# Graph layer with 16 relations, then an expert FFN: gather transformed rows from a table, or gather plain rows and transform the sums

## Chip, cores and metric

The kernel runs on one core of a Trainium2 chip. The metric is the device time of one execution in microseconds; the value used is the median of several timed runs.

## What is computed

3125 nodes have 256 features each. Every node row is normalised, transformed by the matrix of the edge's relation (16 matrices of 256 x 256), weighted, and summed at the edge's destination; 53125 edges are sorted by destination. After a residual a second normalisation and a feed-forward part of two chosen experts (256 to 512 to 256) follow. Cut to what matters here:

```python
transformed = jnp.einsum('ni,rio->rno', layernorm(x), weight)     # 16 relations
msg = transformed[rel_type, src] * norm                           # 53125 edges
x1 = x + jax.ops.segment_sum(msg, dst, num_segments=3125)         # dst is sorted
xf = layernorm(x1)
# routing from the mean of xf: two of 8 experts for all tokens, weights top_w
h = gelu(einsum('nd,edf->enf', xf, W1) + b1)
y = einsum('enf,efd->end', h, W2) + b2
out = x1 + layernorm(sum_e(top_w[e] * y[e]) + xf) * gamma + beta
```

## The kernel before

It is written engine by engine, with semaphores by hand; each engine's order is the order of its program text. There are 25 node tiles of 128 rows, features lie as 256 columns or as two halves of 128 (`KH`), and edges as 104 chunks of 512 (four tiles of 128).

*Stage 1, the table (tile_a, L1084).* For each node tile: DVE's `stats` (L672) and `norm` (L679), two transposes on PE, a split into a rounded and a remaining part (`hi_part` L496, `lo_part` L686), then 8 column groups of 512 times two halves times three products (`split_product`, L1072) with all 16 matrices. ACT and DVE copy the results out of PSUM, SP writes them to the table in HBM: 50000 rows of 1 KB, one for each node and relation. Before that the 16 matrices are loaded and split by ACT, DVE and POOL (L512, L703, L353). The edge lists are loaded and turned into columns in the middle of this stage (`to_columns`, L1105).

*Stage 2, the gather (L400).* Each of 104 chunks has four indirect DMAs on POOL (L395), each fetching 128 rows of the table at src x 16 + relation. ACT copies the indices of a chunk into place (`place_indices`, L548). DVE's `weigh` (L801) makes a 128 x 64 selection matrix per tile: 64 destination nodes from the chunk's first one on, holding the edge weight. PE's `sum_chunks` (L1129) multiplies rows and selection in plain fp32, and DVE's `add_chunk` (L810) adds the 64-node window into `acc` in SBUF. Three iterations of four chunks later, the messages of a node tile are staged (L556), transposed, added to x (`add_messages`, L840), normalised (`reciprocal_root` L822, `normalise` L851) and transposed back into `acc` (`keep`, L561). All engines run loops of 26 iterations here.

*Stage 3, routing and FFN (from L942).* The mean over nodes, a softmax chain, loads of the two experts, and 13 groups of 256 tokens through `ffn1` and `ffn2` in split products. The expert weights `w1_all` are loaded by SP half-way through the gather (L281).

For edge lists that don't fit the windows there is a general branch (`If(general)`), which these inputs don't take.

Of the kernel before, what the change touches and what calls it, by code (L numbers as in the profile page):

```python
# [13 lines left out]
P = 128  # L14
# [10 lines left out]
TROW = N_RELS * D  # L25
NCG = TROW // 512

CHUNK = 512
NCH = -(-N_EDGES // CHUNK)
CT = CHUNK // P  # L30
TAIL = N_EDGES - (NCH - 1) * CHUNK
SLOTS = 4
WIN = 64
NO_NODE = 1 << 20
FBW = 400
NFB = -(-NT * P // FBW)
NIT = NCH // SLOTS
LAG = 3
# [6 lines left out]
ACOLS = NG * TG  # L45
NEWTON = 11
assert NT % 2 == 1 and NCH % SLOTS == 0 and NG == 13


def gnn_ffn(nc, x_in, src_in, dst_in, rel_in, norm_in, w_in, wr_in, br_in, w1_in, b1_in, w2_in, b2_in,  # L50
            gamma_in, beta_in, out):

    table = nc.dram_tensor("table", [NT * P * N_RELS, D], F32, kind="Internal").ap()
    table_tiles = table.rearrange("(t p r) d -> t p (r d)", p=P, r=N_RELS)

    ctx = ExitStack()
    with ctx:
# [17 lines left out]

        x = sb("x", [P, NT, D])
        acc = sb("acc", [P, KH, ACOLS])
        ident = sb("ident", [P, P])
        minus_half = sb("minus_half", [P, 2])
        eps = sb("eps", [P, 2])  # L80
        gamma = sb("gamma", [P, D])
        beta = sb("beta", [P, D])
        wr = sb("wr", [P, KH, N_EXPERTS])
        b1t = sb("b1t", [P, N_EXPERTS * NF])
        b1s = sb("b1s", [P, NQ])
        stat = sb("stat", [P, 2, 6])
        mv1 = sb("mv1", [P, 2, 2])
        var_eps = sb("var_eps", [P, 2])
        rstd1 = sb("rstd1", [P, NT])
        mv2 = sb("mv2", [P, 2])  # L90
        root = sb("root", [P, 3])
        thr_i = sb("thr_i", [NCH, 2], I32)
        thr = sb("thr", [NCH, 2])
        mv3 = sb("mv3", [P, 2, 2, 2])
        rstd3 = sb("rstd3", [P, 2 * NG])
        pair_root = sb("pair_root", [P, 2, 2])

        iota_i = sb("iota_i", [P, WIN], I32)
        iota = sb("iota", [P, WIN])
        idx_col = sb("idx_col", [P, NCH, CT], I32)  # L100
        norm_col = sb("norm_col", [P, NCH, CT])
        idx_now = sb("idx_now", [P, SLOTS, CT], I32)
        w0_row = sb("w0_row", [1, NCH + 1], I32)

        xn = sb("xn", [P, D])
        ht_hi = sb("ht_hi", [P, 2, D], F32R)
        ht_lo = sb("ht_lo", [P, 2, D], F32R)
        acc_stage = sb("acc_stage", [P, D])
        xs_hi = sb("xs_hi", [P, 2, KH, TG], F32R)
        xs_lo = sb("xs_lo", [P, 2, KH, TG], F32R)  # L110
        r_g = region(4 * 4 * TG)
        g = at("g", [P, 2, 2, TG], F32, r_g)
        pair_stage = at("pair_stage", [P, 2, D], F32, r_g)
        pair_xn = at("pair_xn", [P, 2, D], F32, r_g + 8 * D)


        r_big = region(65536)
        w_hi = at("w_hi", [P, NCG, KH, 512], F32R, r_big)
        w_lo = at("w_lo", [P, NCG, KH, 512], F32R, r_big + 32768)
        w1_hi = at("w1_hi", [P, TOP_K, KH, D_FF], F32R, r_big)  # L120
        w1_lo = at("w1_lo", [P, TOP_K, KH, D_FF], F32R, r_big + 8192)
        w2_hi = at("w2_hi", [P, NQ, D], F32R, r_big + 16384)
        w2_lo = at("w2_lo", [P, NQ, D], F32R, r_big + 24576)
        w1_all = at("w1_all", [P, N_EXPERTS, KH, D_FF], F32, r_big + 32768)
        g_hi = at("g_hi", [P, 2, NQ, TG], F32R, r_big + 32768)
        g_lo = at("g_lo", [P, 2, NQ, TG], F32R, r_big + 49152)
        r_cols = region(4096)
        rel_pos = at("rel_pos", [P, NCH, CT], F32, r_cols)
        dst_col = at("dst_col", [P, NCH, CT], F32, r_cols + 1664)
        z = at("z", [P, 2, 2, D], F32, r_cols)  # L130
        r_sel = region(4096)
        sel = at("sel", [P, SLOTS, CT, WIN], F32, r_sel)
        o = at("o", [P, 2, 2, D], F32, r_sel)
        r_stage = region(32768)
        w_raw = at("w_raw", [P, NCG, KH, 512], F32, r_stage)
        t_stage = at("t_stage", [P, 2, TROW], F32, r_stage)
        xl = at("xl", [P, 2 * NG, D], F32, r_stage)
        fb_iota = at("fb_iota", [P, NFB, FBW], F32, r_stage + 1600)
        fb_sel = at("fb_sel", [P, CT, FBW], F32, r_stage + 1600 + 12800)
        fb_norm = at("fb_norm", [P, NCH, CT], F32, r_stage + 1600 + 12800 + 6400)  # L140
        r_gather = region(16384)
        gath = at("gath", [P, SLOTS, CT, D], F32, r_gather)
        src_rows = at("src_rows", [NCH, CHUNK], I32, r_gather)
        rel_rows = at("rel_rows", [NCH, CHUNK], I32, r_gather + 2048)
        dst_rows = at("dst_rows", [NCH, CHUNK], I32, r_gather + 4096)
        norm_rows = at("norm_rows", [NCH, CHUNK], F32, r_gather + 6144)
        srcf_rows = at("srcf_rows", [NCH, CHUNK], F32, r_gather + 8192)
        idxf_rows = at("idxf_rows", [NCH, CHUNK], F32, r_gather + 10240)
        dstf_rows = at("dstf_rows", [NCH, CHUNK], F32, r_gather + 12288)
        relf_rows = at("relf_rows", [NCH, CHUNK], F32, r_gather + 14336)  # L150
        w2_raw = at("w2_raw", [P, NQ, D], F32, r_gather)
        b1_rows = sb("b1_rows", [N_EXPERTS * NF, P])
        w0_rows = sb("w0_rows", [NCH, 2])
        ones = sb("ones", [P, P])
# [1098 lines left out]
```

## Time and profile before

| | us |
|---|---|
| median of three timed runs (1011.73 to 1014.35) | 1013.36 |
| span of the profiled execution | 1121.8 |
| span from the start to 299.7: table | 299.7 |
| 299.7 to 930.0: gather | 630.3 |
| 930.0 to 943.0: last two node tiles | 13.0 |
| 943.0 to the end: routing and FFN | 178.8 |

| engine | busy us | share of the span |
|---|---|---|
| PE | 833.9 | 74% |
| DVE | 443.6 | 40% |
| ACT | 211.7 | 19% |
| POOL | 528.6 | 47% |

The profiled execution is a separate one; of it the span from its first to its last instruction is known. Stage limits are those of the table of stages. PE is the matmul engine, PEld its weight loads, DVE the vector engine, ACT the scalar engine, POOL the engine that issues indirect DMAs, SP the one that issues the others. PEclk is the clock that TensorE was granted, as a share of 2.4 GHz. A busy share is an average over stages, so it is read stage by stage.

### The profile page before, as it was taken

The numbers are of one execution on the slowest core, as the hardware profiler recorded it, in microseconds if no ns is written. First come the engines' busy times: TensorE is split into PE (matmuls) and PEld (weight loads), VectorE is DVE, ScalarE is ACT, GpSimd is POOL, SyncE is SP. The second block draws the span as 40 slices with busy tenths as digits, with TensorE's granted clock in tenths as the row PEclk, the third lists the DMA queues.
The fourth block names the chain that finished last, engine by engine and source line by source line (L and its number), as shares of the span: only waits on it lengthen the run. The fifth ranks groups of instructions, "written<-read, shape, count | busy, mean of one in ns | idle before, by whom it ended". The sixth has DMA issues, their size and how long they took to land.

```text
span 1121.8 us, 15257 instructions
## 1 busy us (share of the span) xinstructions
PE 833.9 (74%) x4269; PEld 759.4 (68%) x4269; DVE 443.6 (40%) x1284; ACT 211.7 (19%) x564; POOL 528.6 (47%) x583
## 2 busy tenths in 40 slices
PE   6999999999656566745666665656666575999994
PEld 5888888887556556645566565656665475899994
DVE  5333333334411232322333222433323244687884
ACT  4222222222100010000001000000100002745542
POOL 5000200002266566565656566665666661466653
PEclk9999999999855555555555555555555555999997
DMA  8644445353433222232222632222232321000000
GB/s 286 243 196 178 206 169 215 159 218 156 178 90 94 89 79 89 84 91 87 83 85 84 234 90 88 84 84 84 84 89 85 95 82 54 1 22 25 19 28 22
DMA packets 39259, 124.16 MB, mean 111 GB/s; under 512 B 8222, under 2 KB 19886, under 8 KB 36170
## 3 DMA queue, kind: packets, MB, share of 16 engines
q0 software_dynamic: 19968, 54.55, 16.3%
q1 hardware_dynamic: 19274, 69.41, 15.9%
q8 instruction: 7, 0.11, 0.0%
q14 instruction: 10, 0.08, 0.0%
HBM read 68.30 MB, written 55.63 MB: 110 GB/s over the span
## 4 chain that ended last, share of the span: by engine, by line
PE 47%; another core or an unknown queue 19%; issue 13%; DVE 10%; DVEq 7%; DMA 1%; ACT 1%; POOL 1%; SPq 0%; ACTq 0%; POOLq 0%
PE bank L1074 13%; PE bank L1076 12%; PE bank L1075 12%; PE bank L1136 9%; DVE sel L805 4%; DVEq L810 3%; DVEq L829 1%; DVEq L805 1%; PE bank L1081 1%; DVE acc L814 1%; DVE root L835 1%; DVE root L836 1%; DVE x L843 1%; DVE root L834 0%
## 5 line engine op out<-in xcount | busy, mean ns | idle before, releaser
L395 POOL DMA_INDIRECT gath<-table,idx_now x416 | 393.9, 947 | 257.8 <-issue 232.1
L1136 PE MATMUL bank<-sel,gath 128*128 128x64 f32 x1664 | 367.5, 421 | 54.9 <-issue 27.2
L1136 PEld LDWEIGHTS bank<-sel,gath 128*128 128x128 f32 x1664 | 359.7, 332 | 69.3 <-issue 60.4
L814 DVE TENSOR_TENSOR acc<-acc,bank 128x128 f32 x104 | 30.0, 289 | 362.6 <-remote 276.4
L1074 PE MATMUL bank<-w_hi,ht_lo 128*128 128x512 f32 x400 | 159.8, 399 | 2.0 <-DVE ht_lo L688 2.0
L1076 PE MATMUL bank<-w_hi,ht_hi 128*128 128x512 f32 x400 | 157.6, 394 | 0.0
L1075 PE MATMUL bank<-w_lo,ht_hi 128*128 128x512 f32 x400 | 157.5, 394 | 0.0
L693 DVE COPY t_stage<-bank 128x512 f32<-128x512 f32 x100 | 69.1, 691 | 170.3 <-PE bank L1076 170.2
L1081 PE MATMUL bank<-ident,acc_stage 128*128 128x128 f32 x46 | 15.2, 434 | 152.9 <-ACT acc_stage L558 148.8
L343 POOL TENSOR_TENSOR var_eps<-mv,eps 128x1 f32<-128x1 f32 (+1 forms) x37 | 7.5, 204 | 256.1 <-DVE mv L677 223.8
L1081 PEld LDWEIGHTS bank<-ident,acc_stage 128*128 128x128 f32 x46 | 6.7, 204 | 156.5 <-issue 156.5
L805 DVE TENSOR_SCALAR sel<-iota,rel_pos,norm_col 128x64 f32<-128x64 f32 x416 | 100.9, 327 | 13.2 <-issue 13.2
L502 ACT ACTIVATE t_stage<-bank 128x512 f32<-128x512 f32 x100 | 59.8, 598 | 182.6 <-PE bank L1076 182.6
L1074 PEld LDWEIGHTS bank<-w_hi,ht_lo 128*128 128x128 f32 x400 | 76.1, 190 | 18.2 <-issue 2.4
L1076 PEld LDWEIGHTS bank<-w_hi,ht_hi 128*128 128x128 f32 x400 | 76.1, 190 | 16.2
L1075 PEld LDWEIGHTS bank<-w_lo,ht_hi 128*128 128x128 f32 x400 | 76.2, 191 | 15.2
L995 DVE TENSOR_TENSOR g_lo<-g,g_hi 128x512 fp32r<-128x512 f32 x52 | 68.3, 1347 | 31.5 <-ACT g_hi L653 31.4
L1074 PE MATMUL bank<-xs_hi,w_lo 128*128 128x256 f32 x208 | 61.6, 296 | 3.8 <-ACT g L647 2.6
L558 ACT ACTIVATE acc_stage<-acc 128x256 f32 (+1 forms) x23 | 9.6, 416 | 272.2 <-DVE acc L814 213.1
L1081 PE MATMUL bank<-ident,xn 128*128 128x128 f32 x96 | 24.6, 349 | 48.5 <-DVE xn L857 34.2
L1075 PE MATMUL bank<-xs_lo,w_hi 128*128 128x256 f32 x208 | 60.1, 289 | 0.0
L1076 PE MATMUL bank<-xs_hi,w_hi 128*128 128x256 f32 x208 | 60.1, 289 | 0.0
(157 smaller groups left out, 913.8 us busy)
## 6 DMA issues: line engine op xcount, KB each, us to landing
table<-t_stage SPq DMA_DIRECT2D x24, 2048.0 KB, 6.3
gath<-table,idx_now POOLq DMA_INDIRECT x416
w_raw<-in_L_gnn_weight_dram SPq DMA_DIRECT2D x16, 256.0 KB, 6.2
w_all<-in_L_ffn_W_dram SPq DMA_DIRECT2D x8, 512.0 KB
out_dram<-o SPq DMA_DIRECT2D x12, 256.0 KB, 2.1
x<-in_x_dram SPq DMA_DIRECT2D x1, 2560.0 KB
table<-t_stage SPq DMA_DIRECT2D x4, 512.0 KB, 3.1
w_raw<-in_L_ffn_W_dram SPq DMA_DIRECT2D x2, 512.0 KB, 4.3
```

The costliest lines, as they stand in the source:

```text
L395: nc.gpsimd.indirect_dma_start(out=gath[:, slot, j, :], out_offset=None, in_=table, in_offset=bass.IndirectOffsetOnAxis(ap=idx_now[:, slot ...
L502: nc.scalar.activation(t_stage[:, b, c * 512:(c + 1) * 512], bank[c % 4][:], ACT.Copy).then_inc(even_out, 1)
L693: nc.vector.tensor_copy(t_stage[:, b, c * 512:(c + 1) * 512], bank[c % 4][:]).then_inc(odd_out, 1)
L805: last = nc.vector.tensor_scalar(sel[:, k, j, :], iota[:], rel_pos[:, c, j], norm_col[:, c, j], ALU.is_equal, ALU.mult)
L810: w0 = dve.value_load(w0_row[0:1, bass.ds(i * SLOTS + k, 1)], min_val=0, max_val=N_NODES - 1)
L814: nc.vector.tensor_tensor(window, window, bank[6 + k % 2][:, 0:KH * WIN].rearrange("p (h w) -> p h w", h=KH), ALU.add).then_inc(acc_added, 1)
L995: V.tensor_tensor(g_lo[:, b, 2 * u:2 * u + 2, :], g[:, u % 2, :, :], g_hi[:, b, 2 * u:2 * u + 2, :].bitcast(F32), ALU.subtract).then_inc(g ...
L1074: mm(out_ap, a_lo, b_hi, start=first, stop=False)
L1075: mm(out_ap, a_hi, b_lo, start=False, stop=False)
L1076: return mm(out_ap, a_hi, b_hi, start=False, stop=last)
L1081: last = nc.tensor.transpose(bank_ap[:, h * P:(h + 1) * P], src[:, h * P:(h + 1) * P], ident[:])
L1136: last = mm(bank[6 + k % 2][:, h * WIN:(h + 1) * WIN], gath[:, k, j, h * P:(h + 1) * P], sel[:, k, j, :], start=j == 0, stop=j == CT - 1)
```

## The change

The table of transformed rows goes. The normalised node rows themselves (3125 x 256) are written to HBM and gathered by `src`; the relation matrices are applied after the sum, as matrices are linear.

- *Prologue.* x is loaded in five groups; DVE takes the statistics, DVE and ACT (7 of 25 tiles) scale, SP stores the rows. POOL and DVE make a key per edge, relation x 28 + (node - first node of the chunk). The matrices are loaded whole, unsplit, in fp32, behind the stores on SP's queue.
- *Gather and sums.* Edges lie in 416 tiles of 128; three tiles make a chunk (139 of them), 11 chunks a super chunk (13). Each tile is one indirect DMA into one of 8 buffers, issued once the tile 8 before it has been used. ACT scales the rows by the edge weight and rounds them (`high_part`), DVE makes the remaining part (`low_part`) and a one-hot selection (`select`): 16 relations x 28 nodes (448 columns) for the first tile of a chunk, 16 x 16 (256) for the two others. PE adds both parts into PSUM, two halves each (`sum_tile`), so that a chunk ends as sums per node and relation. ACT copies 27 of 28 node columns of each relation into `agg`, and DVE adds the first, which the chunk before may share (`keep_chunk`, `join_chunk`).
- *Relation products.* While super chunk s is gathered, PE multiplies the sums of s - 1 by the 16 matrices: 64 fp32 calls of 264 columns (184 in the last super chunk), spread over tiles 3 to 30 of 33 (`transform`). `keep_messages` and `join_messages` copy the result into `acc`.
- *Node tiles* are then added to x, normalised and transposed back two at a time, in super chunk s + 2 (`messages_up`, `add_messages`, `reciprocal_root`, `normalise`, `tokens_down`, `transpose_back`).
- *Loops* of the gather stage are written out: no loop is left there.
- *Moved:* `w1_all` and the b1 rows are loaded after super chunk 11's products; gamma and beta after w1's low parts. DVE waits for both of w2's low parts before its FFN steps. FFN and routing are otherwise the same.

The core of the diff (names of the old stage removed, declarations and the general branch left out):

```diff
+NTL = -(-N_EDGES // P)
+CT = 3
+SC = 11
+WIN = 16
+LO = (0, 4, 12)
+CW = 28
+SELW = N_RELS * CW
+TSEL = N_RELS * WIN
+NW = 264
+NW_LAST = 184
+GS, HS = 8, 4
+TSTART, TEND = 3, 31
+EVAC_LAG = 1
...
+def transform_done(t):
+    s, i = divmod(t, SC * CT)
+    last = min(TEND, NTL - s * SC * CT)
+    return 0 if s == 0 or i < TSTART else min(64, -(-64 * (i - TSTART + 1) // (last - TSTART)))
...
+            for i in range(5):
+                store_h(i)
+            for q in range(4):
                 for kh in range(KH):
+                    sp.dma_start(w[:, 4 * q:4 * q + 4, kh, :],
+                                 w_in[4 * q:4 * q + 4, kh * P:(kh + 1) * P, :].rearrange("r p o -> p r o")
+                                 ).then_inc(w_got, 16)
...
+                for t in range(NTL):
+                    if t >= GS:
+                        pool.wait_ge(glo_ready, t - GS + 1)
+                    V.indirect_dma_start(out=gath[:, t % GS, :], out_offset=None, in_=table,
+                                         in_offset=bass.IndirectOffsetOnAxis(ap=idx_col[:, t:t + 1], axis=0)
+                                         ).then_inc(gathered[t % GS], 16)
...
+            def high_part(t):
+                act.wait_ge(gathered[t % GS], 16 * (t // GS + 1))
+                if t >= HS:
+                    act.wait_ge(tile_summed, t - HS + 1)
+                A.activation(ghi[:, t % HS, :], gath[:, t % GS, :], ACT.Copy, scale=norm_col[:, t:t + 1]
+                             ).then_inc(ghi_ready, 1)
...
+            def keep_chunk(c, off):
+                s, i = divmod(c, SC)
+                act.wait_ge(tile_summed, c * CT + chunk_tiles(c))
...
+                    A.activation(agg[s % 2][:, :, :, bass.ds(off + 1, CW - 1)], chunk_window(c % 2, 1, CW), ACT.Copy
+                                 ).then_inc(agg_copied, 1)
...
+            def low_part(t):
+                dve.wait_ge(ghi_ready, t + 1)
+                V.scalar_tensor_tensor(out=glo[:, t % HS, :], in0=gath[:, t % GS, :], scalar=norm_col[:, t:t + 1],
+                                       in1=ghi[:, t % HS, :].bitcast(F32), op0=ALU.mult, op1=ALU.subtract
+                                       ).then_inc(glo_ready, 1)
+
+            def select(t):
+                if t >= CT:
+                    dve.wait_ge(tile_summed, t - CT + 1)
+                j = t % CT
+                if j == 0:
+                    V.tensor_scalar(sel_first[:], iota[:], key_col[:, t:t + 1], None, ALU.is_equal)
+                else:
+                    V.tensor_scalar(sel_next[:, j - 1, :].rearrange("p (r n) -> p r n", n=WIN),
+                                    iota[:].rearrange("p (r n) -> p r n", n=CW)[:, :, LO[j]:LO[j] + WIN],
+                                    key_col[:, t:t + 1], None, ALU.is_equal)
...
+            def sum_tile(t):
+                c, j = divmod(t, CT)
+                b, k = c % 2, t % HS
+                pe.wait_ge(glo_ready, t + 1)
+                if j == 0 and c >= 2:
+                    pe.wait_ge(agg_copied, c - 1)
+                    pe.wait_ge(agg_joined, c - 2 - (c - 2) // SC)
...
+                    if j == 0:
+                        mm(chunk_window(b, 0, CW)[:, h], ghi[:, k, half], pick_all, start=True, stop=False)
+                    else:
+                        mm(at_[:, h], ghi[:, k, half], pick, start=False, stop=False)
+                    last = mm(at_[:, h], glo[:, k, half], pick, start=False, stop=end)
...
+                    ins = mm(bank[4 + h][:, 0:n], w[:, r, kh, h * P:(h + 1) * P], agg[s % 2][:, kh, r, 0:n],
+                             start=rest == 0, stop=rest == KH * N_RELS - 1)
...
+                for t in range(NTL):
+                    s, i = divmod(t, SC * CT)
+                    sum_tile(t)
+                    upto = transform_done(t)
+                    if upto:
+                        transform(s - 1, done, upto)
...
+                    if s >= 2 and i == 1:
+                        messages_up(s - 2, False)
+                    if s >= 2 and i == 10:
+                        tokens_down(s - 2)
+                transform(NS - 1, 0, 32)
+                messages_up(NS - 2, False)
+                transform(NS - 1, 32, 64)
```

ACT's order beside this: `high_part(t)` for every tile, the copy of a chunk after the high part of the next chunk's first tile, a message copy at tiles 18 and 0 of a super chunk, `transpose_back` at tile 11. DVE's order: `select(t)`, `low_part(t)` for every tile, `join_chunk` after the low part of the next chunk's first tile, message joins at tiles 19 and 0, `add_messages` at tile 2, the root at tiles 4 and 5, `normalise` at tile 7.

## Rows read from the trace of the kernel before

**Rows 1.** Table of stages: us, busy us (x instructions) per engine, PEclk, DMA, GB/s
```profile
0.00:299.70 299.70, 285.93 (x1271) 234.40 (x1271) 116.05 (x221) 80.43 (x141) 41.12 (x75) 0.99 0.51 204
299.70:930.00 630.30, 385.15 (x1730) 365.98 (x1730) 196.31 (x859) 47.50 (x234) 393.92 (x416) 0.50 0.31 93
930.00:943.00 13.00, 8.14 (x36) 7.16 (x36) 3.98 (x14) 3.24 (x17) 0.92 (x2) 0.50 0.01 2
960.80:1106.50 145.70, 144.88 (x1176) 142.96 (x1176) 112.75 (x159) 72.54 (x154) 82.74 (x82) 0.99 0.06 20
...
20.00:60.00 40.00, 40.00 (x179) 32.71 (x178) 14.52 (x31) 9.66 (x18) 5.47 (x13) 1.00 0.72 259
```

**Rows 2.** The gathers: group (busy, mean ns, idle before), then timeline (start, us)
```profile
L395 POOL DMA_INDIRECT gath<-table,idx_now x416 | 393.9, 947 | 257.8 <-issue 232.1 <-ACT idx_now L552 23.6 <-PE bank L1136 1.5
...
515.37 0.94 POOL L395 DMA_INDIRECT gath<-table,idx_now  x1 [3.99 <-issue]
516.62 0.95 POOL L395 DMA_INDIRECT gath<-table,idx_now  x1 [0.30 <-issue]
```

**Rows 3.** Sums of the gather stage: group, one burst in the timeline, its stretch
```profile
L1136 PE MATMUL bank<-sel,gath 128*128 128x64 f32 x1664 | 367.5, 421 | 54.9 <-issue 27.2 <-DMA gath<-table,idx_now 14.5 <-DVE acc L814 12.5
...
607.66 7.08 PE L1136 MATMUL bank<-sel,gath 128*128 128x64 f32 x32
...
606.90:621.90 15.00, 14.89 (x68) 14.34 (x68) 6.89 (x32) 1.52 (x9) 10.20 (x12) 0.50 0.29 87
```

**Rows 4.** Timeline of PE around an idle gap in the table stage
```profile
276.62 0.44 PE L1081 MATMUL bank<-ident,xn 128*128 128x128 f32 x2 [2.61 <-DVE xn L682]
...
278.36 0.63 PE L1076 MATMUL bank<-w_hi,ht_hi 128*128 128x512 f32 x1
278.78 0.63 PE L1074 MATMUL bank<-w_hi,ht_lo 128*128 128x512 f32 x1
...
282.87 0.39 PE L1075 MATMUL bank<-w_lo,ht_hi 128*128 128x512 f32 x1
283.10 0.40 PE L1076 MATMUL bank<-w_hi,ht_hi 128*128 128x512 f32 x1
```

**Rows 5.** Timeline of PE in the FFN: 256 columns, split parts and plain fp32
```profile
956.83 0.28 PE L1075 MATMUL bank<-xs_lo,w_hi 128*128 128x256 f32 x1
956.95 0.28 PE L1076 MATMUL bank<-xs_hi,w_hi 128*128 128x256 f32 x1
957.16 0.48 PE L1217 MATMUL bank<-b_pair,w_rows 1*128 1x256 f32 x1
...
957.16 1.12 PE L1217 MATMUL bank<-b_pair,w_rows 1*128 1x256 f32 x4
```

**Rows 6.** Groups of DVE and ACT of shapes near those of the change
```profile
L673 DVE BATCH_NORM_STATS2 stat<-x 128x6 f32 (+1 forms) x25 | 10.4, 416 | 3.4 <-DMA x<-in_x_dram 3.4
L857 DVE TENSOR_SCALAR xn<-x,mv,root 128x256 f32 x23 | 9.7, 423 | 7.7 <-issue 4.1 <-DVE root L836 3.5
L762 DVE TENSOR_SCALAR pos_rows<-dstf_rows,w_rows 104x512 f32<-104x512 f32 x1 | 0.5, 477 | 0.0
L766 DVE SCALAR_TENSOR_TENSOR miss_rows<-pos_rows,srcf_rows 104x512 f32<-104x512 f32 x1 | 0.7, 682 | 0.0
L814 DVE TENSOR_TENSOR acc<-acc,bank 128x128 f32 x104 | 30.0, 289 | 362.6 <-remote 276.4 <-PE bank L1136 43.4 <-issue 37.2
L502 ACT ACTIVATE t_stage<-bank 128x512 f32<-128x512 f32 x100 | 59.8, 598 | 182.6 <-PE bank L1076 182.6
L558 ACT ACTIVATE acc_stage<-acc 128x256 f32 (+1 forms) x23 | 9.6, 416 | 272.2 <-DVE acc L814 213.1 <-issue 59.1
```

**Rows 7.** Timeline of DVE and POOL at the split of w2
```profile
952.50 0.75 DVE L989 TENSOR_SCALAR w_raw<-w_raw,w_cols 128x1024 f32<-128x1024 f32 x1 [2.49 <-DMA w_raw<-in_L_ffn_W_dram]
...
954.43 2.41 POOL L459 TENSOR_TENSOR w_lo<-w_raw,w_hi 128x1024 fp32r<-128x1024 f32 x1 [10.20 <-ACT w_hi L636]
954.50 2.89 DVE L989 TENSOR_SCALAR w_raw<-w_raw,w_cols 128x1024 f32<-128x1024 f32 x1
```

**Rows 8.** Timeline between the last window add and the mean
```profile
936.10 0.29 DVE L814 TENSOR_TENSOR acc<-acc,bank 128x128 f32 x1 [3.03 <-PE bank L1136]
...
943.02 0.20 DVE L943 TENSOR_REDUCE mean<-mean_sum 128x2 f32<-128x50 f32 x1 [1.70 <-ACT acc L606]
```

More of the change, by code:

```diff
@@ new lines, in _ @@
+            rstd_group(0)
+            after(V.memset(ident[:], 0.0))
+            V.affine_select(out=ident[:], in_=ident[:], compare_op=ALU.not_equal, fill=1.0, base=0,
+                            pattern=[[-1, P]], channel_multiplier=1).then_inc(consts_ready, 1)
+            pool.wait_ge(consts_ready, 1)
+            for j in range(CT):
+                last = V.memset(lo_rows[:, :, j * P:(j + 1) * P], float(LO[j]))
+            after(last)
+            V.iota(iota_i[:], [[1, SELW]], base=0, channel_multiplier=0)
@@ new lines, in _ @@
+            for i in range(2):
+                last = V.tensor_scalar(pos_rows[:, i, :], dstf_rows[:, i, :], dstf_rows[:, i, 0:1], None, ALU.subtract)
+            after(last)
+            V.tensor_tensor(in_tile[:], pos_rows[:], lo_rows[:], ALU.subtract).then_inc(pos_ready, 1)
+            rstd_group(2)
+            pool.wait_ge(rel_got, 48)
+            after(V.tensor_copy(relf_rows[:], rel_rows[:]))
+            after(V.tensor_scalar(key_rows[:], relf_rows[:], float(CW), 0.0, ALU.mult, ALU.add))
@@ new lines, in _ @@
+            stats(0)
+            stats(1)
+            norm(0)
+            stats(2)
+            norm(1)
+            stats(3)
+            norm(2)
+            stats(4)
+            norm(3)
+            dve.wait_ge(float_rows, 2)
+            after(V.tensor_scalar(miss_rows[:], dstf_rows[:], float(NO_NODE // 2), None, ALU.is_lt))
+            dve.wait_ge(pos_ready, 1)
+            after(V.scalar_tensor_tensor(out=miss_rows[:], in0=in_tile[:], scalar=float(WIN), in1=miss_rows[:],
+                                         op0=ALU.is_ge, op1=ALU.mult))
@@ new lines, in _, with seg @@
+            after(V.tensor_scalar(offf[:, whole:NC], w0[:, whole:NC], w0[:, whole:whole + 1], None, ALU.subtract))
+            firsts = w0[:, 0:NS * SC - SC + 1].rearrange("p (one k) -> p one k", one=1)[:, 0, ::SC]
+            at_ = [0]
+            def seg(n):
+                at_[0] += n
+                return bad[:, at_[0] - n:at_[0]]
+            V.scalar_tensor_tensor(out=seg(NC - 1), in0=w0[:, 1:NC], scalar=float(1 - CW), in1=w0[:, 0:NC - 1],
+                                   op0=ALU.add, op1=ALU.subtract)
@@ new lines, in _ @@
+            V.tensor_tensor(seg(NC - 1), last[:, 0:NC - 1], w0[:, 1:NC], ALU.subtract)
+            V.tensor_scalar(seg(NC), offf[:], float(CW - AW), None, ALU.add)
+            V.scalar_tensor_tensor(out=seg(NS - 1), in0=firsts[:, 1:NS], scalar=float(1 - NW), in1=firsts[:, 0:NS - 1],
+                                   op0=ALU.add, op1=ALU.subtract)
+            dve.wait_ge(consts_ready, 3)
+            V.scalar_tensor_tensor(out=seg(NS - 1), in0=firsts[:, 1:NS], scalar=-1.0, in1=low[:, 0:NS - 1],
+                                   op0=ALU.mult, op1=ALU.add)
@@ new lines, in normalise @@
+            def normalise(s):
+                for i, t in enumerate(node_tiles(s)):
+                    rows = slice(0, rows_of(t))
+                    V.tensor_scalar(xl[rows, t, :], x[rows, t, :], mv2[rows, i, 0:1], root[rows, 1, i:i + 1],
+                                    ALU.subtract, ALU.mult).then_inc(xl_ready, 1)
+            dve.wait_ge(meta_copied, 3)
+            dve.wait_ge(rows_ready, 1)
+            general = dve.value_load(w0_row[0:1, NS:NS + 1], min_val=0, max_val=1)
+            with dve.If(general):
+                dve.wait_ge(acc_padded, 1)
+                dve.wait_ge(tails_zeroed, 1)
```

1354 lines of the change are left out of this document (663 added, 691 removed).

## The prediction

> **What bounds the kernel now.** I read the table of stages first. Four stretches make up the span: the table of products, 299.7 us with PE busy 286 us at a granted clock of 0.99; the gather stage, 630 us with PE busy 61% at 0.50; 13 us of hand-over; and the FFN, whose main part holds PE busy 145 of 146 us [rows 1]. So the first and last stages are TensorE's, and the middle one is not. There I read POOL: 416 gathers, 394 us busy and 258 us idle before them; inside a run one follows the other every 1.25 us (0.95 plus 0.30), and now and then 4 us are lost [rows 2]. 416 x 1.25 = 520 us, so about 110 of the 630 us are such stalls. They come from the loop: the window add of the last chunk of an iteration, the staging copy behind it, and the index copies queued behind that on ACT. PE works there in fp32 bursts of 32 matmuls of 64 columns, 7.08 us a burst, and stays at the lower level [rows 3].
>
> Only the profile's span (1121.8 us) is on record for the profiled execution; the timed runs have a median of 1013.4 us, 108 us less. The PE-bound stages have little to lose: a 512-column product follows the next after 0.23 us [rows 4], which at 2.4 GHz is 0.213 us of columns. So I put most of the 108 us on the gathers (0.26 us on each of 416) and make the sum in profile time.
>
> **The change part by part.** *Removed:* the whole first stage (299.7 us), its table writes, the index copies on ACT, the window adds in SBUF, and the stalls of the loop.
>
> *Prologue.* x (3.2 MB), the edge lists (0.85), the normalised table (3.2) and the matrices (4.2) are 11.5 MB on SP's queue; at 259 GB/s [rows 1] that is 44 us. The stores sit behind DVE's normalising: 25 tiles of statistics at 0.42 us [rows 6], 18 of scaling at 0.42 [rows 6], plus aggregation and the edge arithmetic, some 30 us in all. The matrix loads are queued behind the stores on SP, and PE waits for all of them before its first sum, so 44 us stretch to about 55 us. Bounds 46 (all DMA) and 70 (nothing overlapped).
>
> *Sums of one 128-edge tile.* A chunk of three tiles needs two products of 448 and ten of 256 columns. 256 columns follow each other after 0.12 us [rows 5]; 448 are 448/512 of 0.23, or 0.20. That is 1.6 us a chunk, 0.53 us a tile, at the upper clock.
>
> *The relation products.* 64 calls for each of 13 super chunks, in plain fp32. The old gather sums show two records per call (832 calls, 1664 records [rows 3]). The one place with many columns at the upper level is the b2 product: one 256-column record took 0.48 us, four took 1.12, so each further one 0.213 us [rows 5]. 264 columns: 0.22 a record, 0.44 us a call. That row has one contracted row instead of 128; bounds for a call are 0.24 (one pass, as the 0.12 row) and 0.6. I take 0.44, because the b2 rows have the same type and nearly the same width.
>
> *A super chunk* has 33 tiles, and 28 of them carry 2.29 product calls: 0.53 + 1.01 = 1.54 us, 43 us together. Beside them the gathers (1.25 us) run ahead and wait for buffers. DVE, per tile, does a selection of 448 or 256 elements (the nearest row, 512 elements against one scalar column, 0.48 us) and a two-input low part of 256 (512 took 0.68) [rows 6]: about 0.8 us, and per chunk a joining add of 0.3 or less and a register load. ACT does a 256-element scaling (0.42) per tile and an 864-element copy out of PSUM per chunk (512 took 0.60, so 0.9 to 1.0) [rows 6]. Both are below 1.54 us. At a chunk's end PE must wait for ACT's copy, the next high part, and DVE's join, selection and low part, some 2.1 us; meanwhile PE has a tile of sums and two sets of products queued, 2.7 us. So that chain is hidden. Where no products run (tiles 31, 32, 0, 1, 2) it is not: the PSUM copy, the message copy of 0.4 us and a register load put 3 us before tile 1, and DVE's node addition, statistics and aggregation (2 us, ahead of the next selection in its queue) open another 2 to 3 us before tile 3. I count 8 us for these five tiles, 1 us for the back transposes at tile 11, and 43 + 9 = 52 us.
>
> *The clock.* At 276.62 PE had been idle for 2.61 us after a dense run; soon after, 512-column products come 0.42 us apart, and 4 us later 0.23 again [rows 4]. Each super chunk has two holes of nearly this size. I add 2 us: 54 us.
>
> *The sum.* Prologue 55. Super 0 has no products; it goes at the gather's pace, 33 x 1.25 less a head start, 40. Supers 1 to 11: 11 x 54 = 594. Super 12 has 20 tiles with all 64 calls: 28 + 11 + 6 = 45. Tail: the last products, 184 columns, 64 x 0.31 = 20 us; then messages, node additions, Newton roots and transposes. Before, the same steps took from 936.10 to 943.02, 6.9 us [rows 8]; with the copy, the join and the root chain I take 11. FFN from 943.02 to the end: 179, unchanged. 55 + 40 + 594 + 45 + 31 + 179 = 944 us. In timed runs super 0's gathers save about 0.26 us each on the 25 that are not hidden: **937 us**.
>
> Costed at nothing: the 4.2 MB of expert weights are now loaded after super 11's products, 16 us at 259 GB/s, hidden under the 31 us tail (up to 16 us if not); gamma and beta come behind them on SP and are first needed a full FFN group later; DVE's new wait for w2's low parts ends when POOL's second subtraction does, which PE waits for anyway. Unknown of the trace: the strided selection and copy shapes. They are bounded by the contiguous rows below and by twice them above, which would make DVE the bound at 1.6 us a tile, no more than PE's 54 / 33 = 1.64.
>
> **The rivals.**
> *Selection and gather shut each other out (slower).* The row at 954.50 shows a DVE scalar operation of 2.89 us while POOL computes, where the same one at 952.50 took 0.75 [rows 7]. The selections are of that kind, 416 times, beside POOL's gathers all the time. For it: the old gather stage has hardly such an operation, so its undisturbed 0.95 us gathers prove nothing. Against: there POOL was reading and writing SBUF with all lanes, here it writes descriptors. If both the selection and the low part exclude the 0.95 us generation, a tile costs 0.95 + 0.30 + 0.35 + 0.30 = 1.9 us: 55 + 416 x 1.9 + 31 + 179 = 1055 us. It decides from 1.80 us a tile on, where the sum reaches 1013. The Trainium skill, SBUF — State Buffer, Who interferes with whom, makes this a rule: a DVE operation in a two-port mode and a GpSimd one exclude each other for a whole instruction. No row here shows it for gathers.
>
> *The clock stays at the lower level (slower).* For it: whole bursts of fp32 in the gather stage, 15 us with PE busy 14.9, at 0.50 [rows 3]. Against: those were bound by weight loads (LDWEIGHTS busy as long as the matmuls), these stream 264 columns per pass; and 256-column work holds 0.99 in the FFN [rows 1]. Price: a tile 2 x 1.54 = 3.1, a super 97 us, in all about 1470 us. A sixth of the supers' time at that level would already cost the gain.
>
> *The chain is not hidden:* 0.7 us more at each of 139 chunk ends, 97 us, 1034 us.
>
> *The profile stretches everything by the same share:* 944 x 1013.4 / 1121.8 = 853 us. Against it stands the 0.23 us row above.
>
> **How the numbers follow.** Forecast 0.55 (895 to 985 by itself: product call 0.41 to 0.48, prologue 46 to 70); shut-out 0.17; lower clock 0.10; chain 0.08; even stretch 0.10. Leaving out the lower clock, the upper third of the shut-out and the lower half of the even stretch gives 860 to 1065 us, about 8 in 10. This measurement can tell about 0.3%. Faster: 0.55 + 0.10 and a tenth of the shut-out, 0.67. Within 0.3%: 0.04. Slower: 0.29.
>
> **What would show it.** Right: PE busy over 90% of the stretch from about 60 to 735 us, clock near 0.9, gathers with idle time before them that ends on DVE's low part, records of the relation products 0.22 us apart. The shut-out would show as gathers longer than 0.95 us and selections far over 0.5 us, with PE waiting for DVE. The lower clock would show as 0.5 through the middle slices and product records 0.44 us apart. An open chain would show as a PE gap at every third tile. The forecast is wrong if a super chunk takes over 60 us or under 46.

## The result, and the profile after

The changed kernel takes 946.95 us (median of four executions, 944.0 to 958.05) against 1013.44 us for the kernel before, measured beside it: ratio 0.9368, 95% interval 0.9316 to 0.9421. It is faster, by 66 us; 937 us had been forecast. The profiled execution is one of the four, 944.0 us with a span of 942.2.

First the page of the changed kernel: busy time of the engines, and the span in 40 slices (busy tenths of PE, granted clock).

```profile
PE 799.2 (85%) x4691; PEld 713.3 (76%) x4691; DVE 531.2 (56%) x1515; ACT 401.9 (43%) x873; POOL 546.1 (58%) x548
PE   1056998989899898989989898998989949999993
PEclk9999899989999999999999999999999969999997
```

Then its two largest groups (count, busy us, mean ns, idle before and what ended it):

```profile
L463 POOL DMA_INDIRECT gath<-table,idx_col x416 | 425.3, 1022 | 242.3 <-DVE glo L802 186.7 <-issue 55.5
L1172 PE MATMUL bank<-agg,w 128*128 128x264 f32 (+1 forms) x1664 | 416.8, 382 | 0.2 <-issue 0.2
```

And the two waits of PE that matter (us in total, times, longest):

```profile
PE agg_ps L1153 <- DVE glo L802: 44.0, 23, 19.0
PE agg_ps L1155 <- DVE glo L802: 38.2, 32, 2.4
```

The gather stage is PE's now: 8 or 9 in nearly every slice from 100 to 730 us, at the upper clock, where the kernel before held 61% at 0.50 [rows 1, 3]. POOL issues the same 416 gathers, but most of its idle time (186.7 of 242.3 us) no longer ends on its own queue [rows 2]; it ends on DVE's low part, that is, on buffers that come free as PE goes on. PE itself waits for low parts 55 times only, not once for each of 416 tiles; the longest of these waits, 19.0 us, is the one before the first sum.

Now the table of stretches, as in [rows 1], cut where a super chunk's first sum starts, once over four super chunks at a time (columns: stretch, its length, busy us of PE, PEld, DVE, ACT and POOL, PEclk, DMA share, GB/s):

```profile
0.00:53.60 53.60, 4.18 (x28) 3.29 (x28) 30.45 (x102) 12.08 (x23) 34.92 (x50) 1.00 0.74 229
53.60:93.40 39.80, 28.45 (x132) 22.08 (x133) 23.94 (x71) 20.94 (x40) 30.66 (x31) 0.96 0.34 100
...
305.50:523.90 218.40, 198.72 (x1072) 173.63 (x1072) 118.94 (x388) 98.54 (x216) 134.81 (x132) 0.97 0.27 80
...
687.50:734.00 46.50, 42.38 (x217) 36.71 (x216) 19.16 (x66) 16.39 (x37) 13.55 (x14) 0.96 0.14 40
734.00:754.50 20.50, 20.30 (x131) 20.31 (x132) 4.41 (x21) 0.39 (x1) 0.00 (x0) 1.00 0.57 207
754.50:764.50 10.00, 2.68 (x16) 1.67 (x14) 4.44 (x21) 2.60 (x19) 0.00 (x0) 0.72 0.00 0
764.50:942.20 177.70, 155.32 (x1234) 152.48 (x1234) 127.26 (x194) 80.48 (x173) 92.85 (x90) 0.92 0.08 26
```

The forecast's sum can be laid beside it line by line: prologue 53.6 (55), super chunk 0 39.8 (40), super chunks 1 to 11 from 93.4 to 687.5, 594.1 (594), super chunk 12 46.5 (45), last products and tail 30.5 (31), FFN 177.7 (179); together 942.2 (944). What remains to be asked is what a super chunk of 54.5 us consists of. Two stretches show it, one with products, and the pause, from the start of the last product of one super chunk to the start of the first of the next:

```profile
368.28:413.17 44.89, 43.60 (x241) 38.38 (x240) 23.55 (x77) 19.98 (x45) 27.53 (x28) 1.00 0.27 80
413.17:423.25 10.08, 6.11 (x31) 5.04 (x30) 6.28 (x23) 4.65 (x10) 5.78 (x6) 0.83 0.26 78
```

While products run, PE is 97% busy; in the pause 61%, and the mean clock there is 0.83. The timeline of the pause (start, us; in brackets idle time before and its end) shows the two gaps:

```profile
414.81 0.89 ACT L588 ACTIVATE agg<-agg_ps 128x864 f32 x1 [1.45 <-PE agg_ps L1156]
...
415.60 0.38 ACT L597 ACTIVATE acc<-bank 128x263 f32 x1
415.88 0.21 DVE L831 TENSOR_TENSOR agg<-agg,agg_ps 128x32 f32 x1 [1.24 <-PE agg_ps L1156]
...
417.11 0.16 DVE L839 TENSOR_TENSOR acc<-acc,bank 128x1 f32 x1 [1.01 <-issue]
417.18 0.35 DVE L813 TENSOR_SCALAR sel_next<-iota,key_col 128x256 fp32r<-128x256 f32 x1
417.44 0.48 DVE L802 SCALAR_TENSOR_TENSOR glo<-gath,norm_col,ghi 128x256 fp32r<-128x256 f32 x1
...
417.97 0.58 PE L1155 MATMUL agg_ps<-sel_next,ghi 128*128 128x256 f32 x1 [2.36 <-DVE glo L802]
418.35 0.42 PE L1156 MATMUL agg_ps<-sel_next,glo 128*128 128x256 f32 x1
...
420.08 0.75 DVE L848 TENSOR_TENSOR x<-x,bank 128x256 f32<-128x256 f32 x2 [1.51 <-PE bank L1187]
420.75 0.74 DVE L853 BATCH_NORM_STATS2 stat<-x 128x6 f32<-128x256 f32 x2
...
422.50 0.47 PE L1153 MATMUL agg_ps<-sel_first,ghi 128*128 128x448 f32 x1 [1.60 <-DVE glo L802]
```

The first gap (2.36 us before tile 1) is copy, message copy, join, a register load (1.01 us in which DVE does nothing), selection, low part. Behind it a 256-column sum shows 0.42 us, where it shows 0.28 at the upper clock; the granted clock from 417.90 to 420.00 is 0.50. The second gap (1.60) is the node addition and the statistics ahead of DVE's next selection.

### The profile page after: what moved, and what is told of

The parts are those of the page before. It is cut to its first block, busy times and chain, and to the rows that moved or that the text cites. A ratio compares the mean times of both kernels' runs of the same rounds, so it can differ in the third digit from the quotient of the medians.

```text
span 942.2 us, 15033 instructions
## 1 busy us (share of the span) xinstructions
PE 799.2 (85%) x4691; PEld 713.3 (76%) x4691; DVE 531.2 (56%) x1515; ACT 401.9 (43%) x873; POOL 546.1 (58%) x548
## 4 chain that ended last, share of the span: by engine, by line
PE 72%; DVE 13%; issue 7%; ACT 2%; DMA 2%; POOL 1%; DVEq 1%; SPq 1%; ACTq 0%; POOLq 0%
PE bank L1172 34%; PE agg_ps L1156 9%; PE agg_ps L1155 8%; PE agg_ps L1153 6%; DVE glo L802 4%; PE agg_ps L1111 3%; PE agg_ps L1113 2%; PE agg_ps L1112 2%; PE bank L1112 2%; PE bank L1111 2%; PE bank L1113 2%; DVE sel_next L813 1%; PE bank L1187 1%; DVE x L848 1%; ACT acc L563 1%
## 5 line engine op out<-in xcount | busy, mean ns | idle before, releaser
L463 POOL DMA_INDIRECT gath<-table,idx_col x416 | 425.3, 1022 | 242.3 <-DVE glo L802 186.7
L1172 PE MATMUL bank<-agg,w 128*128 128x264 f32 (+1 forms) x1664 | 416.8, 382 | 0.2 <-issue 0.2
L1172 PEld LDWEIGHTS bank<-agg,w 128*128 128x128 f32 x1664 | 289.7, 191 | 32.0 <-ACT agg L588 0.6
L588 ACT ACTIVATE agg<-agg_ps 128x864 f32 x126 | 114.9, 912 | 297.7 <-PE agg_ps L1156 297.7
L1155 PE MATMUL agg_ps<-sel_next,ghi 128*128 128x256 f32 x554 | 197.3, 376 | 38.2 <-DVE glo L802 38.2
L802 DVE SCALAR_TENSOR_TENSOR glo<-gath,norm_col,ghi 128x256 fp32r<-128x256 f32 x416 | 198.6, 477 | 45.7 <-ACT ghi L571 45.3
L571 ACT ACTIVATE ghi<-gath,norm_col 128x256 fp32r<-128x256 f32 x416 | 181.0, 501 | 18.2 <-DMA gath<-table,idx_col 18.2
L1153 PE MATMUL agg_ps<-sel_first,ghi 128*128 128x448 f32 x278 | 122.0, 461 | 44.4 <-DVE glo L802 44.0
L1155 PEld LDWEIGHTS agg_ps<-sel_next,ghi 128*128 128x128 f32 x554 | 112.0, 202 | 60.8 <-DVE glo L802 50.5
L1156 PE MATMUL agg_ps<-sel_next,glo 128*128 128x256 f32 x554 | 152.1, 295 | 0.0
L1156 PEld LDWEIGHTS agg_ps<-sel_next,glo 128*128 128x128 f32 x554 | 112.7, 204 | 5.6
```

Of the source, the lines that this page charges most:

```text
L463: V.indirect_dma_start(out=gath[:, t % GS, :], out_offset=None, in_=table, in_offset=bass.IndirectOffsetOnAxis(ap=idx_col[:, t:t + 1], axis=0)
L571: A.activation(ghi[:, t % HS, :], gath[:, t % GS, :], ACT.Copy, scale=norm_col[:, t:t + 1]).then_inc(ghi_ready, 1)
L588: A.activation(agg[s % 2][:, :, :, bass.ds(off + 1, CW - 1)], chunk_window(c % 2, 1, CW), ACT.Copy).then_inc(agg_copied, 1)
L802: V.scalar_tensor_tensor(out=glo[:, t % HS, :], in0=gath[:, t % GS, :], scalar=norm_col[:, t:t + 1], in1=ghi[:, t % HS, :].bitcast(F32), o ...
L1153: mm(chunk_window(b, 0, CW)[:, h], ghi[:, k, half], pick_all, start=True, stop=False)
L1155: mm(at_[:, h], ghi[:, k, half], pick, start=False, stop=False)
```

## Experiments

**Is it the products that set the pace?** 60 of 64 product calls of each super chunk are left out.

```diff
+                    if 0 < rest < KH * N_RELS - 1:
+                        continue
                     ins = mm(bank[4 + h][:, 0:n], w[:, r, kh, h * P:(h + 1) * P], agg[s % 2][:, kh, r, 0:n],
```

> Leaves out 60 of the 64 relation products of each super chunk (the first and the last of each half stay), so most of the messages are missing. Theory A (the products on PE set the pace from super chunk 1 on): each super chunk falls from 54.5 us to the pace of the gathers, 33 x 1.25 = 41 us, super 12's 20 tiles to 25; 55 + 416 x 1.26 + 12 (tail without 20 us of products) + 167 = 758 us, with POOL hardly idle and PE idle more than half of the gather stage. Theory B (the gathers or the chain high part, selection, low part set the pace and the products lie beside them): less than 30 us are saved, over 910 us. Theory C (A, and a gather takes 1.0 us instead of 1.25 when the run is only timed): 660 us timed beside a span of about 760.

Measured: 846.86 us beside a span of 845.0. That is 100 us less, so B falls; but it is 89 us more than A gave, and C falls as well, since span and time are nearly the same. Four super chunks (5 to 8) of this kernel in the table of stretches, its gathers, and PE's longest wait, in this order:

```profile
281.20:474.10 192.90, 131.97 (x593) 105.11 (x593) 118.94 (x388) 98.52 (x216) 134.48 (x132) 0.79 0.31 91
```
```profile
L463 POOL DMA_INDIRECT gath<-table,idx_col x416 | 422.4, 1015 | 172.0 <-DVE glo L802 101.5 <-issue 70.6
```
```profile
PE agg_ps L1155 <- DVE glo L802: 139.7, 128, 2.5
```

A super chunk takes 192.9 / 4 = 48.2 us, 1.46 us a tile, with no engine near full: PE is 68% busy, at a mean clock of 0.79, and POOL 70%. POOL still waits for low parts, and PE waits for a low part 128 times at L1155 alone, about once a chunk, up to 2.5 us. So something between gathers and products holds the kernel, and it looks like a chain of engines, not one engine; PE's lower clock stays a rival until the next runs.

**Is it the selections?** The same kernel, with selections written for the first three tiles only.

```diff
-                    select(t)
+                    if t < CT:
+                        select(t)
```

> As no_products, and DVE writes the one-hot selections for the first three tiles only, so all sums are wrong and 413 of 416 selections are left out. If selections and gathers shut each other out in part (gathers took 1.02 us in the changed kernel, 0.95 in the kernel before), the gathers go back to 0.95 us and the time falls by 416 x 0.07 = 30 us or more against no_products. If they do not, the gathers keep their length and the time stays within 6 us of no_products, because POOL's own 1.25 us a tile is the limit.

Measured: 789.44 us, 57 us less than no_products. Neither expectation came: the gathers went from 1.015 to 0.979 us each, 416 x 0.036 = 15 us, half of what the first one asked for, and the time fell by far more than that. The other 42 us don't show in the gathers. By itself this run is not conclusive: a selection taken away shortens the chain as well. The next one keeps the selections and shortens the chain elsewhere.

**Is it the chunk's end?** (That is the chain from a chunk's last sum through ACT's copy and DVE's join to the next selection and low part.) no_products again, with ACT's copy and DVE's join of a finished chunk one tile later in their queues. ACT's copies overlap in their columns, so each now waits for the one before; that wait is over long before.

```diff
-EVAC_LAG = 1
+EVAC_LAG = 2
...
                 act.wait_ge(tile_summed, c * CT + chunk_tiles(c))
+                if i:
+                    act.wait_ge(agg_copied, c)
```

> As no_products (60 of 64 relation products left out), and ACT's copy and DVE's join of a finished chunk come one tile later in their queues. Theory A (without products the chunk's end is the limit: last sum, copy of 0.91 us, join 0.2, next selection 0.36, low part 0.48, and PE has one tile of sums meanwhile): with one more tile queued the 1.47 us a tile of no_products fall to near the gathers' 1.3, 55 + 416 x 1.32 + 12 + 167 = 783 us instead of 847. Theory B (the gathers, or PE at a lower clock, are the limit there): 837 us or more.

Measured: 787.55 us, with all selections in place, which is theory A (783). Four super chunks of this kernel in the table of stretches, its gathers, and then the gathers of no_products_no_select:

```profile
262.50:433.90 171.40, 127.41 (x594) 101.60 (x593) 126.47 (x388) 106.39 (x216) 131.18 (x133) 0.83 0.36 102
```
```profile
L463 POOL DMA_INDIRECT gath<-table,idx_col x416 | 414.3, 996 | 126.6 <-issue 79.7 <-DVE glo L804 46.9
```
```profile
L463 POOL DMA_INDIRECT gath<-table,idx_col x416 | 407.1, 979 | 131.2 <-issue 90.4 <-DVE glo L802 40.9
```

171.4 / 4 / 33 = 1.30 us a tile, and that is POOL's own pace: 0.996 busy and 126.6 / 416 = 0.30 between two gathers, as in [rows 2]. PE's clock, 0.83, is hardly higher than in no_products, so the lower clock alone was not the limit. A tile thus takes 1.65 us with the products (54.5 / 33), 1.46 without them, and 1.30 with the chunk's end moved as well. But 1.46 is no fixed price of the chunk's end. In super chunk 0 of the changed kernel the same chain runs without products, and there also without the steps on messages and node tiles; PE waits for the low part of each chunk's second tile (two neighbouring chunks, then the stretch):

```profile
66.68 0.38 PE L1155 MATMUL agg_ps<-sel_next,ghi 128*128 128x256 f32 x1 [1.27 <-DVE glo L802]
...
70.23 0.39 PE L1155 MATMUL agg_ps<-sel_next,ghi 128*128 128x256 f32 x1 [1.23 <-DVE glo L802]
...
64.00:85.30 21.30, 13.80 (x73) 9.97 (x73) 13.71 (x43) 12.54 (x24) 16.43 (x17) 1.00 0.34 99
```

From 66.68 to 70.23 are 3.55 us for three tiles, 1.18 us a tile, at a clock of 1.00. So the 1.46 of no_products holds at its clock of 0.79 and with the other steps beside it; how much each of them adds is not separated.

As for the selections: between these two lists of gathers lie 0.996 - 0.979 = 0.017 us, but the two kernels also differ in the chunk's end. Between no_products and no_products_no_select, where the selections alone differ, it is 0.036 us, and in lag2 below, with all selections, a gather takes 0.983. So a selection costs a gather a few hundredths of a us at most.

**Can the pause be filled?** The products are spread over all 33 tiles, from tile 3 to tile 2 of the next super chunk; the steps on messages and node tiles move with them.

```diff
-    s, i = divmod(t, SC * CT)
-    last = min(TEND, NTL - s * SC * CT)
-    return 0 if s == 0 or i < TSTART else min(64, -(-64 * (i - TSTART + 1) // (last - TSTART)))
+    s, i = divmod(t - TSTART, SC * CT)
+    last = min(SC * CT, NTL - TSTART - s * SC * CT)
+    return (0, 0) if s <= 0 else (s - 1, -(-64 * (i + 1) // last))
```

> The products of a super chunk are spread over 33 tiles (tile 3 to tile 2 of the next super chunk) instead of 28, and the steps on its messages move 3 to 4 tiles later; nothing is left out. Theory A (five tiles without products are holes in which PE waits for the chain of high part, selection and low part; PE's own work is 64 x 0.44 + 33 x 0.53 = 46 us a super chunk): super chunks fall from 54.5 to 46 to 48 us, 865 us in all (range 850 to 880). Theory B (the holes come from the steps on messages and node tiles, and move along with them): within 10 us of 947.

Measured: 908.67 us, ratio to the kernel before 0.8984 (0.8959 to 0.9009). The pause is gone and the clock is 1.00 in these super chunks, so B falls; but they take 206.0 / 4 = 51.5 us, not 46 to 48, and the time lies outside A's range too:

```profile
296.20:502.20 206.00, 194.25 (x1075) 165.49 (x1073) 120.73 (x388) 98.61 (x217) 136.59 (x132) 1.00 0.29 85
```

**Chunk's end or PE's own work?** Two kernels: the later copy and join on top of this one (all_tiles_lag2), and products in blocks of 5 or 6 calls behind every third tile (all_tiles_by_chunk).

```diff
-                    if upto:
+                    if upto and (t % CT == CT - 1 or t == NTL - 1):
                         transform(which, done, upto)
```

> products_all_tiles with the same later copy and join; nothing is left out. Theory A (a super chunk of 50.7 us instead of the 46 of PE's own work is the chunk's end again, PE waits for the low part): 46 to 48 us a super chunk, 870 us (860 to 885). Theory B (PE's own work is 50 us: a sum costs 0.65 us of PE's time behind a product, not 0.53): within 8 us of 909.

> products_all_tiles with the products issued once a chunk (5 or 6 calls behind every third tile) instead of after every tile; nothing is left out. Theory A (the first matmuls of sums behind a product begin 0.1 to 0.2 us late, 33 times a super chunk): 22 such changes less, 3 to 4 us a super chunk, 870 to 880 us. Theory B (the chunk's end is the limit): the block of 2.7 us covers copy and join, but three tiles of selections and low parts then have to fit beside 1.8 us of sums; 890 to 930 us.

Measured: all_tiles_lag2 882.04 us, ratio 0.8722 (0.8694 to 0.8751); all_tiles_by_chunk 923.87 us, ratio 0.9137 (0.9108 to 0.9167). The first lies in theory A's range by its time, but its super chunks are longer than A's 46 to 48 us; the second lies in the range of its theory B. Four super chunks of the first in the table of stretches, and one tile of its timeline on PE:

```profile
285.60:482.40 196.80, 190.40 (x1074) 167.92 (x1073) 121.20 (x388) 99.40 (x217) 135.13 (x132) 1.00 0.31 89
```
```profile
426.88 1.05 PE L1174 MATMUL bank<-agg,w 128*128 128x264 f32 x4
427.58 0.48 PE L1157 MATMUL agg_ps<-sel_next,ghi 128*128 128x256 f32 x1
...
428.24 1.05 PE L1174 MATMUL bank<-agg,w 128*128 128x264 f32 x4
```

A super chunk takes 196.8 / 4 = 49.2 us instead of 51.5, so 2.3 us of it were the chunk's end. PE's own work is 64 x 0.44 + 33 x 0.53 = 46 us, and of the 3.2 us above it 1.6 are idle (196.8 - 190.4, by 4) and 1.2 the transposes of the node tiles. PE is 97% busy. In this tile theory A of the blocks has nothing to stand on: from 426.88 to 428.24 are 1.36 us, and four records of 0.22 and four sums of 0.12 are just that; a change from products to sums costs no time here. So the blocks had nothing to win, and they lose 15 us against products_all_tiles. A likely reason is that a block holds back the one buffer of the wide selection, for which DVE waits 51.1 us in all, against 6.1 in products_all_tiles. But PE's waits for low parts only grow from 40.7 to 50.7 us, so how the 15 us come about is argued, not shown.

```profile
DVE sel_first L811 <- PE agg_ps L1156: 51.1, 75, 3.2
```

**What does the chunk's end cost in the changed kernel itself?** Only EVAC_LAG and its wait, as above; the products stay where the change put them.

> The changed kernel with ACT's copy and DVE's join of a finished chunk one tile later, and the products where the change put them (28 of 33 tiles); nothing is left out. Theory A (the chunk's end costs only where no products run: super chunk 0 and five tiles of each later one): 3 us in super chunk 0 and 0.3 us for each of the five tiles, 1.5 us a super chunk, 947 - 3 - 17 = 927 us. Theory B (the holes are the steps on messages and node tiles alone): 940 us or more. Theory C (the chunk's end costs beside the products too): 920 us or less.

Measured: 903.86 us, ratio 0.8926 (0.8902 to 0.8951), 43 us less than the changed kernel. By its number that is theory C, but the stretches say where: super chunk 6, with products and in the pause behind it, to be laid beside the two lines of the changed kernel above, which are of the same super chunk.

```profile
350.25:394.37 44.12, 43.33 (x241) 38.45 (x240) 24.83 (x79) 20.41 (x45) 28.05 (x29) 1.00 0.30 86
394.37:401.30 6.93, 4.43 (x30) 3.84 (x29) 5.63 (x21) 4.58 (x9) 4.39 (x5) 1.00 0.28 86
```

Beside the products it gains 0.77 us in 28 tiles, in the pause 3.15 us, of which 1.47 are idle time of PE and 1.68 its busy time; the pause's clock goes from 0.83 to 1.00. So A had the place right and its size wrong: PE stays at the upper clock here, and the sums of the pause show their 0.28 us again. Over four super chunks (5 to 8) the gain is a little smaller than in this one:

```profile
292.60:497.30 204.70, 193.38 (x1075) 170.40 (x1074) 121.59 (x388) 100.34 (x217) 129.60 (x133) 0.99 0.30 86
```

218.4 - 204.7 = 13.7 us, 3.4 a super chunk. The two repairs don't add up (38 and 43 us alone, 65 together), most likely because both work on the same pause.

**Was the start late?** Three zero fills leave POOL's queue ahead of the first gather, and PE waits for the matrices only before their first use.

```diff
+            V.memset(acc[:, :, N_NODES:ACOLS], 0.0).then_inc(acc_padded, 1)
+            V.memset(agg[0][:, 0, 3:N_RELS, 192:AW], 0.0).then_inc(acc_padded, 1)
+            V.memset(agg[0][:, 1, :, 192:AW], 0.0).then_inc(acc_padded, 1)
             pool.wait_ge(rows_ready, 1)
-            V.memset(agg[0][:, :, :, 192:AW], 0.0).then_inc(tails_zeroed, 1)
-            V.memset(acc[:, :, N_NODES:ACOLS], 0.0).then_inc(acc_padded, 1)
-            pool.wait_ge(acc_padded, 1)
+            V.memset(agg[0][:, 0, 0:3, 192:AW], 0.0).then_inc(tails_zeroed, 1)
...
-                V.memset(agg[1][:, :, :, 192:AW], 0.0).then_inc(tails_zeroed, 1)
...
-            pe.wait_ge(w_got, 16 * 8)
...
+                    if t == SC * CT:
+                        pe.wait_ge(w_got, 16 * 8)
```

> Three zero fills (2.2 + 0.6 + 2.2 us) leave POOL's queue ahead of the first gather (two go to POOL's idle time before, one to DVE in super chunk 0), and PE waits for the relation matrices only before their first use. Theory A (super chunk 0 goes at the gather's pace, so its start sets its end): the first gather goes out at 38.5 instead of 44.5 us, and the whole ends 6 us earlier, 941 us. Theory B (the matrix loads, 4.2 MB on SP's queue just then, slow the first gathers, or super chunk 0 ends on something else): first gather early, end unchanged, 947 us.

> all_tiles_lag2 and early_start together; nothing is left out. If the three edits act on different stretches, 882 - 5 = 877 us. If PE, now 97% busy from super chunk 1 on, makes up for a late start by itself (gathers ahead are worth nothing), 882 us.

Measured: early_start 941.84 us, ratio 0.93 (0.9268 to 0.9332), whose interval overlaps that of the changed kernel; all_tiles_lag2_early 879.61 us, ratio 0.8691 (0.8668 to 0.8715), against 882.04 for all_tiles_lag2, whose interval overlaps too. So the times decide neither question. In the trace of early_start the first gather goes out 4.1 us earlier, at 40.39 instead of 44.46, and super chunk 1 starts at 90.7 instead of 93.4 (the timeline of its POOL and ACT there):

```profile
40.39 1.22 POOL L464 DMA_INDIRECT gath<-table,idx_col  x1 [1.86 <-issue]
...
47.88 0.51 ACT L572 ACTIVATE ghi<-gath,norm_col 128x256 fp32r<-128x256 f32 x1 [15.69 <-DMA gath<-table,idx_col]
```

POOL then issues nothing for 1.86 us (1.33 at the same branch in the changed kernel), and the first rows arrive 7.5 us after their issue, beside the loads of the matrices, where it is 5.9 us in the changed kernel and 2.8 in the median of all gathers. So about 3 of the 6 us show in the trace. Which half of the edit, POOL's fills or PE's wait, brought them is not separated. all_tiles_lag2_early has the lowest time of all kernels here that leave nothing out, 13% below the kernel before.

**Where were the 108 us between span and time of the kernel before?** The kernel before, unchanged, was profiled once more.

> The kernel before, unchanged, for the own time of a profiled execution beside its span. If the profile stretches this kernel: a span near 1122 us beside a time near 1122 for that execution, while its other executions take 1013. If the span on record was of a rare slow execution: a span near 1012.

Measured: 1010.87 us with a span of 1009.0. The group of the gathers and the table of stages of this execution (the 13.25 us of the last node tiles left out):

```profile
L395 POOL DMA_INDIRECT gath<-table,idx_now x416 | 393.8, 947 | 149.6 <-issue 126.4 <-ACT idx_now L552 23.2
```
```profile
0.00:299.60 299.60, 285.84 (x1271) 234.34 (x1271) 116.29 (x221) 80.53 (x141) 41.21 (x75) 0.99 0.51 204
299.60:820.00 520.40, 399.32 (x1740) 370.56 (x1740) 195.74 (x862) 53.87 (x238) 393.84 (x416) 0.50 0.38 113
...
833.25:1009.00 175.75, 152.87 (x1234) 151.46 (x1234) 113.56 (x193) 80.18 (x173) 97.89 (x90) 0.93 0.08 25
```

Beside [rows 1, 2] every stage keeps its length but the gather, 520.4 us instead of 630.3; the gathers keep their 0.947 us, and the idle time before them falls by 108.2 us, from 257.8 to 149.6. In the recorded execution 47 pauses of a few us, like the 3.99 us in [rows 2], held just this time; here there is none. The profile does not stretch gathers. The prediction put the pauses down to the loop, but the same loop runs here without them; why that one execution had them is open.

## Why the prediction was right, step by step

The signs that were named beforehand came: from 60 to 735 us PE is busy 91% at a clock of 0.96, most of POOL's idle time ends on DVE's low part, and product records follow each other 0.22 us apart.

```profile
60.00:735.00 675.00, 611.90 (x3270) 531.36 (x3269) 362.13 (x1173) 304.68 (x655) 413.43 (x404) 0.96 0.27 80
```

*What bounds the kernel.* Right for the first and last stage. For the gather stage the step that failed is the one on the 108 us: the prediction had both numbers in hand, 110 us of stalls in the stage and 108 us between span and time, and put the difference on the 416 gathers. It lay in the stalls. So the gathers cost 1.25 us in an ordinary execution too, and the last term, 7 us less for 25 faster gathers, should not have been there: 944 instead of 937, with 946.95 measured.

*Prologue*, 55 us: 53.6, and on the path that was named, PE's wait for the matrices. The trace puts PE's wait of 19.0 us before its first sum down to DVE's low part, but that part was done 2.2 us earlier:

```profile
50.88 0.55 DVE L802 SCALAR_TENSOR_TENSOR glo<-gath,norm_col,ghi 128x256 fp32r<-128x256 f32 x1 [5.57 <-ACT ghi L571]
...
53.65 0.74 PE L1153 MATMUL agg_ps<-sel_first,ghi 128*128 128x448 f32 x1 [18.96 <-DVE glo L802]
```

The last load of the matrices lands at 49.2 us (issued at 39.7, 9.5 us to landing), and PE's first sum follows 4.5 us later, with a register load and a branch in between; in all_tiles_lag2 it lands at 51.4, and the first sum follows 4.9 us later, at 56.27, again long after the low part. In early_start, where PE doesn't wait for the matrices there, its first sum starts at 48.96, before they have landed. The sum left out 5 us of zero fills ahead of the first gather on POOL, which ran beside these loads.

*Sums and products.* 0.53 us a tile of sums: 256-column sums follow each other 0.12 us apart and 448-column ones 0.20 [rows 5]; right. A product call of 0.44: a group of four records beside a single one, in the changed kernel,

```profile
411.63 0.39 PE L1172 MATMUL bank<-agg,w 128*128 128x264 f32 x1
...
412.51 1.05 PE L1172 MATMUL bank<-agg,w 128*128 128x264 f32 x4
```

gives (1.05 - 0.39) / 3 = 0.22 us a record, 0.44 a call, and the last 64 calls of 184 columns take 20.5 us (20). A row with one contracted row [rows 5] priced 128 of them. 28 tiles with products take 44.9 us where 43 and 1 for the back transposes were forecast, and the pause 10.1 where it was 8 and 2 for the clock. Within the pause two errors offset each other, which was luck: PE's two gaps were put at 5 to 6 us and measure 2.36 and 1.60, while its busy time is 6.11 us, more than five tiles of sums (2.65) and the 2 us for the clock together.

*DVE and ACT.* The unknown strided shapes came out near the contiguous bound: selections 0.36 and 0.45 us, low part 0.48, scaling 0.50, the copy 0.91.

*The chunk's end is hidden:* right where products run (0.77 us to be gained there in the super chunk shown), but with little room: with the products spread thinner, over all tiles, the later copy gained 2.3 us a super chunk. In the pause it costs more than its own idle time, because of the clock behind the gap.

*Costed at nothing.* Right for the expert weights: routing to the first FFN matmul takes 6.4 us in both kernels, so the 16 us of loads are hidden. Right for DVE's wait for w2's low parts: the FFN takes 177.7 us, and 178.8 and 175.8 in the two executions of before.

*The rivals.* Selection and gather shut each other out: gathers did grow, from 0.947 to 1.022 us, but selections of 0.36 and 0.45 us show nothing of such a wait, and the runs put the cost of a selection at a few hundredths of a us a gather. The longer gathers of the changed kernel are mostly those that POOL begins after a wait; in the pause above,

```profile
418.19 1.21 POOL L463 DMA_INDIRECT gath<-table,idx_col  x1 [0.98 <-DVE glo L802]
...
419.70 0.94 POOL L463 DMA_INDIRECT gath<-table,idx_col  x1 [0.31 <-issue]
```

no selection runs beside either of them. Why a gather behind a wait takes longer is open. The rule of the Trainium skill, SBUF — State Buffer, Who interferes with whom, that one of a DVE operation in a two-port mode and a GpSimd one blocks for the whole of the other, isn't borne out for these gathers beside these selections; no run shows whether the selections are in such a mode. Lower clock: 0.97 in the gather stage, with 0.83 in the pause shown. Even stretch: ruled out by before_again. The chain was the rival to take more seriously: moving the chunk's end gained 43 us.

## What to carry to other kernels

Before a difference between a profiled and a timed execution is spread over all instructions of a kind, look for irregular pauses of the same total; a second profile settles it. When a cost is called hidden, compute the pace of the chain without its cover too, and at which clock: here 1.18 us a tile at a clock of 1.00 and 1.46 at 0.79, under 1.65 with the cover. And look at the few places where the cover is missing by design: in the changed kernel PE was idle 4.9 us of a super chunk (218.4 - 198.7, by 4), 4.0 of them in the pause of 10, and two small edits aimed at it took another 65 us.

## What the runs showed of the hardware

In the pause shown, PE idles for 2.36 us behind a dense run, and from 417.90 to 420.00 us its granted clock is 0.50, the lower of its two levels: the sums show 0.42 us instead of 0.28, and the pause of 10 us has a mean clock of 0.83. With the later copy the longest gap of the same pause is 1.96 us and its clock 1.00. The length of a gap alone does not settle it, though: in lag2 another pause, whose longest gap is 1.54 us, has a mean clock of 0.94.

```profile
291.44:298.35 6.91, 5.03 (x30) 4.18 (x29) 5.80 (x22) 4.61 (x9) 4.83 (x5) 0.94 0.30 87
```

The executions of the changed kernel go the same way, 944.0 us at a mean clock of 0.957 and 958.05 at 0.936. The first gather of early_start, 128 rows of 1 KB, reaches ACT 7.5 us after its issue, while 4 MB of matrices are being loaded on another queue; the median of all gathers is 2.8 us. No run shows by itself that the loads are the reason.
